# Adding up normalised rows on DVE in place of products on PE, in the first phase of a graph network

### What is the reference?

```python
h = jnp.maximum(_layernorm(x, axis=-1), 0.0)
x = x + _L0_gnn_ref(h, edge_index, ...)          # first phase
h = jnp.maximum(_layernorm(x, axis=-1), 0.0)
# in the second layer, with nodes = h:
msg = messages + jnp.mean(nodes, axis=0)
```

### Which lines change?

The first 42 node blocks are summed by PE as before. For later node blocks and for all 28 destination blocks, DVE multiplies the scale and the shift of each row's normalisation by its weight, so that the row comes out as zero where it doesn't count, and then adds the whole block to a tile `row_sums` of 128 x 512. `KeepTotal` adds the four parts of that tile to `acc` with four products. The original scale and shift are still kept for the next phase. The ring of normalised node blocks has three places in place of four.

```diff
@@ RowStage.vector
         def remember(b):
             self.ln2.shift_ready.wait(dve, b + 1)
             nc.vector.tensor_copy(self.remember[0][0:self.rows, b], self.ln2.part(self.ln2.m.rstd, b)[:, 0])
-            nc.vector.tensor_copy(self.remember[1][0:self.rows, b], self.ln2.part(self.ln2.m.shift, b)[:, 0])
+            nc.vector.tensor_copy(self.remember[1][0:self.rows, b], self.ln2.part(self.ln2.m.shift, b)[:, 0]).then_inc(self.masked, 1)
+            dve.wait_ge(self.masked, 2 * b + 1)
+            rep = c.rep[0:self.rows, b * TPB:(b + 1) * TPB]
+            nc.vector.tensor_tensor(self.ln2.part(self.ln2.m.rstd, b)[:, 0], self.remember[0][0:self.rows, b], rep, ALU.mult)
+            nc.vector.tensor_tensor(self.ln2.part(self.ln2.m.shift, b)[:, 0], self.remember[1][0:self.rows, b], rep, ALU.mult).then_inc(
+                self.masked, 1)
+
+        def add_up(b):
+            self.normed.wait(dve, b + 1)
+            self.total.wait(dve)
+            self.total.add(("d", b), flat(e.hn[0:self.rows, b % e.DH]), self.rows)
...
-            return [(m + 1, finish), (m + 2, inverse2), ...
+            return [(m + 4, add_up), (m + 1, finish), (m + 2, inverse2), ...
@@ RowStage.scalar
         def apply2(b):
             self.y_ready.wait(act, b + 1)
             if b >= e.DH:
-                self.summed.wait(act, b - e.DH + 1)
+                self.total.wait_for(act, ("d", b - e.DH))
+            act.wait_ge(self.masked, 2 * b + 2)
@@ RowStage.tensor
-        def sum_up(b):
-            self.normed.wait(pe, b + 1)
-            for t in range(TPB):
-                i = b * TPB + t
-                last = nc.tensor.matmul(self.total, e.hn[0:self.rows, b % e.DH, t], c.rep[0:self.rows, i:i + 1], start=False, stop=False)
-            last.then_inc(self.summed.sem, 1)
@@ FirstNodes
-    DX, DY, DH, D2, G = 13, 5, 2, 4, 2
+    DX, DY, DH, D2, G = 13, 5, 2, 3, 2
@@ FirstNodes.vector
                 nc.vector.tensor_copy(c.n_rstd[:, first:b + 1], self.ln2.part(self.ln2.m.rstd, b))
-                nc.vector.tensor_copy(c.n_shift[:, first:b + 1], self.ln2.part(self.ln2.m.shift, b))
+                nc.vector.tensor_copy(c.n_shift[:, first:b + 1], self.ln2.part(self.ln2.m.shift, b)).then_inc(self.kept, 1)
+                if b >= self.alone:
+                    dve.wait_ge(self.kept, self.ln2.nth(b))
+                    weight = c.node_weight[:, first:b + 1]
+                    nc.vector.tensor_tensor(self.ln2.part(self.ln2.m.rstd, b), c.n_rstd[:, first:b + 1], weight, ALU.mult)
+                    nc.vector.tensor_tensor(self.ln2.part(self.ln2.m.shift, b), c.n_shift[:, first:b + 1], weight, ALU.mult).then_inc(
+                        self.masked, 1)
+
+        def add(b):
+            if b >= self.alone:
+                dve.wait_ge(self.normed, b + 1)
+                self.sums.wait(dve)
+                self.sums.add(("n", b), flat(self.h2[:, b % self.D2]), P)
+
+        return [(16, add), (11, finish), ...
@@ FirstNodes.scalar
             if b >= self.D2:
-                act.wait_ge(self.summed, b - self.D2 + 1)
+                if b - self.D2 >= self.alone:
+                    self.sums.wait_for(act, ("n", b - self.D2))
+                else:
+                    act.wait_ge(self.summed, b - self.D2 + 1)
+            if b >= self.alone:
+                act.wait_ge(self.masked, (b - self.alone) // self.G + 1)
@@ FirstNodes.tensor
         def sum_up(b):
+            if b >= self.alone:
+                return
@@
+class RowSums:
+    def wait(self, eng):
+        eng.wait_ge(self.added, self.adds)
...
+    def wait_for(self, eng, block):
+        eng.wait_ge(self.added, self.after[block])
...
+    def add(self, block, rows, n):
+        self.adds += 1
+        self.after[block] = self.adds
+        return self.nc.vector.tensor_tensor(self.rows[0:n, :], self.rows[0:n, :], rows, ALU.add).then_inc(self.added, 1)
@@ KeepTotal.tensor
-            self.nc.tensor.matmul(self.acc[:, 0:1], self.c.ident[:, :], self.c.nothing[:, :], start=False, stop=True).then_inc(self.closed, 1)
+            self.sums.wait(pe)
+            for t in range(TPB):
+                last = self.nc.tensor.matmul(self.acc[:, 0:1], self.sums.rows[:, t * P:(t + 1) * P], self.c.ones[:, 0:1],
+                                             start=False, stop=t == TPB - 1)
+            last.then_inc(self.closed, 1)
@@ first_phase
-        st["n"] = FirstNodes(w, c, N, x, dram.n_x1, acc[:, 0:1], c.tail)
+        st["n"] = FirstNodes(w, c, N, x, dram.n_x1, acc[:, 0:1], min(42, N // 2 * 2), row_sums, c.tail)
```

### What did one profiled run look like?

How to read it: one execution, slowest core, us unless ns; L and a number is a source line. 1 busy time by engine, 2 the same in 40 slices (tenths; PEclk the granted TensorE clock), 3 DMA queues, 4 the chain that set the end, 5 groups by cost and what they waited for, 6 DMA issues and landing times. The chain is left out here.

```text
span 2763.3 us, 52485 instructions
## 1 busy us (share of the span) xinstructions
PE 2293.1 (83%) x14940; PEld 1866.2 (68%) x14940; DVE 2158.5 (78%) x8561; ACT 1950.3 (71%) x4978; POOL 1242.9 (45%) x1193
## 2 busy tenths in 40 slices
PE   5668777888899588999999999299999998877763
PEld 1256665767789456667767665289988997767653
DVE  9878887764577289998888999588888868899641
ACT  1269887875587588987878898366666658889641
POOL 7767777727500488221111222466444000076176
PEclk9889998998999799999999999699999999999897
DMA  4466657878898455554444443335444338855662
GB/s 117 126 171 184 177 160 207 241 202 237 228 252 218 120 156 169 168 163 132 134 143 129 133 153 123 128 104 150 126 131 134 109 91 242 270 170 165 186 199 64
DMA packets 586011, 449.70 MB, mean 163 GB/s; under 512 B 48779, under 2 KB 487046, under 8 KB 585717
## 3 DMA queue, kind: packets, MB, share of 16 engines
q1 hardware_dynamic: 552948, 414.75, 51.1%
q0 software_dynamic: 32768, 31.53, 5.2%
HBM read 285.17 MB, written 181.84 MB: 169 GB/s over the span
## 5 line engine op out<-in xcount | busy, mean ns | idle before, releaser
L234 POOL TENSOR_TENSOR b_g_ln_rstd<-b_g_ln_var,minus_half 128x4 f32<-128x4 f32 x126 | 154.8, 1229 | 490.2 <-DVE b_g_ln_var L218 490.2
L246 ACT ACTIVATE c_n_hn<-c_n_x,c_n_ln_shift,c_n_ln_rstd 128x128 f32<-128x128 f32 x720 | 296.0, 490 | 1.7 <-DVE c_n_ln_shift L240 1.7
L442 POOL DMA_INDIRECT c_arena<-d_x,at_src x100 | 99.6, 996 | 299.3 <-DMA c_arena<-s_x 273.6
L442 POOL DMA_INDIRECT b_e_x<-d_x,at_src x100 | 111.8, 1118 | 211.8 <-DMA b_e_x<-s_x 184.3
L1830 PE MATMUL b_p_y<-b_center,b_g_eT 128*128 128x128 f32 x1008 | 196.3, 277 | 7.0 <-DVE b_g_eT L1659 7.0
L1831 PE MATMUL b_p_y<-b_center,b_g_nT 128*128 128x128 f32 x1008 | 195.2, 275 | 0.0
L1771 ACT ACTIVATE b_g_zn<-b_p_y,b_g_ln_rstd 128x128 f32<-128x128 f32 x504 | 143.9, 374 | 61.6 <-POOL b_g_ln_rstd L234 61.6
L2178 PE MATMUL c_n_t<-ident,c_n_hn 128*128 128x128 f32 x784 | 121.9, 279 | 71.7 <-ACT c_n_hT L2152 48.3
L2052 PE MATMUL c_p_f<-c_w_w_film,c_arena 128*128 128x256 f32 x800 | 176.8, 379 | 0.0
L2152 ACT ACTIVATE c_n_hT<-c_n_t 128x512 f32<-128x512 f32 x196 | 116.4, 594 | 84.4 <-PE c_n_t L2178 84.2
L1830 PEld LDWEIGHTS b_p_y<-b_center,b_g_eT 128*128 128x128 f32 x1008 | 152.5, 189 | 30.9 <-DVE b_g_eT L1659 27.3
(11 more groups left out here) (290 smaller groups left out, 7650.8 us busy)
## 6 DMA issues: line engine op xcount, KB each, us to landing
n_x<-a_n_y SPq DMA_DIRECT2D x98, 256.0 KB
b_g_h<-n_x SPq DMA_DIRECT2D x98, 256.0 KB, 3.1
b_g_x<-n_x SPq DMA_DIRECT2D x98, 256.0 KB, 3.6
n_x<-b_g_y SPq DMA_DIRECT2D x98, 256.0 KB
c_n_x<-n_x SPq DMA_DIRECT2D x98, 256.0 KB, 3.0
a_n_x<-in_x SPq DMA_DIRECT2D x97, 256.0 KB, 4.7
out<-c_n_y SPq DMA_DIRECT2D x97, 256.0 KB, 3.3
a_e_window<-msg SPq DMA_DIRECT2D x56, 256.0 KB, 4.3
```

Of the source, the lines that this page charges most:

```text
L234: self.nc.gpsimd.tensor_tensor(self.part(self.m.rstd, b)[:, 0], self.part(self.m.var, b)[:, 0], minus_half[0:self.rows, :], ALU.pow).then_ ...
L246: last = self.nc.scalar.activation(out[:, t], x[:, t], ACT.Relu, bias=self.column(self.m.shift, b, t), scale=self.column(self.m.rstd, b, t))
L442: nc.gpsimd.indirect_dma_start(out=self.x(b)[:, t], out_offset=None, in_=table, in_offset=bass.IndirectOffsetOnAxis(ap=column(b * TPB + t) ...
```

### How fast was the old version?

| | |
|---|---|
| time, median of 3 runs | 2763.92 us (2762.91 to 2765.28) |
| the profiled execution: its time, its span | 2764.98 us, 2763.3 us |
| PE busy | 2293.1 us, 83% |
| DVE busy | 2158.5 us, 78% |
| ACT busy | 1950.3 us, 71% |
| POOL busy | 1242.9 us, 45% |
| first and last product into `acc` for node blocks | 158.2 us, 910.9 us from the start |

### What was predicted before the run?

The prediction took no engine as full from 500 to 600 us and PE as the limit from 800 us, then DVE. 12 us won early less 6 us lost at the end made 6 us less: 2758 us, range 2737 to 2776.

### Faster or slower?

New time over old: 1.0168, so slower.

The changed kernel takes 2811.09 us (median of 4 runs, 2805.36 to 2814.36) where the kernel before took 2763.41 us beside it: a ratio of 1.0168, with a 95% interval of 1.0152 to 1.0184. That is 47.7 us lost. The profiled execution took 2810.47 us, with a span of 2808.6 us.

A forecast was written before the change was run, and what follows sets the result against it.

The forecast's parts named there:

- side case: First phase: ACT's second node-block normalisation waits for DVE's masks, DVE and ACT run in lockstep, early gain vanishes: 2772 us.
- The early gain: Before 800 us: 35 us less on PE, the most occupied engine, should give back about a third, 12 us.
- The end: From 800 us: DVE gets some 35 us new work and becomes the limit, PE's 42 us not won, 6 us longer.
- DVE's prices: First phase: 84 DVE additions at about 0.61 us each, 112 small mask multiplications near 0.16 us alone, perhaps 0.1 back to back.
- PE was to lose some 80 us: First phase: 672 PE records removed at 0.12 us each, about 42 us after 800 us and some 35 before.

### Why was the prediction wrong?

**The main cause was in it, but only as a side case and at less than half of its price.** The change makes ACT's second normalisation of a node block wait for DVE's masks, one position of the plan later than before, and this wait is the main cause of the loss: the kernel took 2811 us where 2758 us, 6 us faster, were forecast. The sum that gave the forecast has no term for the wait. The prediction named it as the strongest way to a slower time, at 2772 us, so 14 us above the forecast. With the masks made one position earlier and nothing else changed, the kernel took 2775.3 us: the wait is 36 of the 48 us. With only such a wait put into the kernel before, without masks or additions, it took 2785.3 us, 19 us more. The step that failed is the pricing: the wait was taken to eat up an expected gain, so that its cost could be no more than that gain and a little. What it brought was idle time of its own, 61.0 us of ACT in 24 waits. In one that was followed, PE waited 2.85 us for ACT's next copy, and DVE then 3.94 us for PE's product. Nor is the price simply the sum of the idle time: 22.2 and 17.2 us of it stand in two stretches that grew by 23.7 and 21.8 us, and 21.6 us in the stretch between them, which took 153.1 us before and after. That ACT would wait could have been read from the plan: masks are made for a pair of blocks, 13 positions behind the first step of the odd one, and the even block is normalised 14 positions behind its own first step, which is the same position, so ACT waits for the last thing that DVE does in the very position in which ACT wants it.

**The early gain was not there.** The prediction expected about a third of PE's 35 us before 800 us back, since PE was the most occupied engine. That gain wasn't there, even with the masks made one position earlier. The first stretch with sums on DVE, between the last stores of two edge stages (437.7 to 606.2 us in the kernel before), then took 171.4 us where it had taken 168.5. DVE's waits for PE's product there fell from 35.6 to 20.2 us, but DVE's busy time grew from 124 us in 166 to 142 us in 169: what DVE no longer waited for it now spent on the sum. Nor was PE the most occupied there: ACT was, and stayed, the fullest at 86%. In the next stretch, to 759.3 us, PE was the fullest (128 of 154 us; DVE 87, ACT 85), and there too nothing was won: PE fell to 112 us in the changed kernel, and the length stayed 153.1 us. DMA moved 234 GB/s there both times; what holds that stretch was not tested. "Perfetto Trace Analysis" of the Trainium skill, section "Identifying the Most-Contended Engine", says to optimise the engine of highest occupancy first, and not to go by PE's busy share for its headroom. The trace agrees as far as it goes: in the stretch where ACT was the fullest, PE's share fell from 84% to 73%, and no time was won; relieving ACT was not tried.

**The end was right once the wait is out of the way, in the mechanism and in its size.** The prediction said that DVE would become the limit from 800 us on, with some 35 us of new work, that PE's 42 us wouldn't be won, and that the stretch would be 6 us longer. In the changed kernel itself the last stretch, from 759.3 us of the kernel before to the finished sum, grew by 21.8 us, with DVE at 84% and so not full. With the masks one position earlier it took 161.1 us where it had taken 154.2, so 6.9 us more; DVE had 140.9 of 152 us, 93% and 34.9 us more than before, and PE fell from 95% to 71%. Putting the destination blocks back on PE as well brought the time down by 6.4 us, to 2768.8 us, the time of the kernel before within 0.2%.

**DVE's prices were right, PE's was not.** An addition lasts 0.69 us and a small product 0.16, but the next instruction can start before the end (0.61 us behind an addition that started at 813.65 us). The prediction allowed for it: at 0.61 and 0.1 us its 84 additions and 112 products make 62 us, and DVE's busy time grew by 64. PE was to lose some 80 us and lost 44. Part of the rest may be the clock: between 500 and 600 us PE's granted clock was 0.93 where it had been 1.00, so that the other products took longer; how much that is was not measured.

What stays open: the wait cost 19 us in the kernel before and 36 us in the changed one. Leaving the additions out gave 17.7 us back (2793.4 us), up to 8.6 us of which they may cost without the wait; putting them behind the masks in DVE's queue gave back nothing beyond noise (2809.1 us). So they make the wait dearer, but not by standing directly ahead of the masks. Without them the kernel is still 8 us slower than the kernel before with the wait alone, and these aren't traced to anything.

### What carries over to other kernels?

When a change adds a product that another engine waits for, work out at which position of the plan each side stands, on in-order queues, before counting busy time: here a wait that moved by one position cost 36 us, and all the rest of the change some 9. Work moved off a busy engine brought nothing where the engine that took it over had been waiting for the first one; add its new work to its old and compare with its idle time in that stretch. Read each stretch by itself: the same wait cost about its full length in one and nothing in the next. A synchronisation can be tried by itself, with no work attached, and so can its removal.

### What did the runs show of the hardware?

After one idle time of PE, which followed a wait of ACT for a mask, PE's granted clock fell for a while. The first lines show products of PE in the changed kernel before the idle time (520.72 us) and behind it, each line a pair of records. The second show the stretches around it (length; busy us of PE, PEld, DVE, ACT, POOL; granted clock; DMA share, GB/s):

```profile
520.72 0.38 PE L640 MATMUL a_e_p_y<-a_e_window,same 128*112 128x128 f32 x2
...
528.52 0.38 PE L640 MATMUL a_e_p_y<-a_e_window,same 128*112 128x128 f32 x2
...
529.60 0.63 PE L640 MATMUL a_e_p_y<-a_e_window,same 128*112 128x128 f32 x2
...
532.68 0.38 PE L640 MATMUL a_e_p_y<-a_e_window,same 128*112 128x128 f32 x2
```

```profile
525.00:527.80 2.80, 0.04 (x1) 0.00 (x0) 2.51 (x16) 2.22 (x7) 2.19 (x3) 1.00 0.58 151
527.90:529.00 1.10, 1.10 (x10) 1.06 (x11) 0.00 (x0) 1.10 (x4) 0.49 (x1) 1.00 0.92 284
529.00:531.40 2.40, 2.40 (x15) 2.40 (x14) 0.00 (x0) 2.35 (x7) 1.00 (x2) 0.53 0.42 147
```

PE did nothing for 2.85 us, ran again at the full level of 2.4 GHz for about 1 us, then had 0.53 granted on the mean of 2.4 us, so nearly all of it at 1.2 GHz, though it was busy without a gap; a pair of records took 0.63 us in place of 0.38. Over the last stretch the granted clock was 0.94 in the changed kernel (781 to 948 us), 1.00 in the kernel before (760 to 903 us) and 0.98 in the changed kernel with early masks (763 to 915 us). So it seems that a wait on ACT is charged to PE a second time, after it is over; how much of the 36 us that is was not measured by itself.
